# Weight rounding in place in five staging slots, GpSimd drains replaced by semaphore waits, a third B buffer, scale rows made by TensorE, and a running maximum of h by two operations a unit

**Profile.** The page is one execution under the profiler, slowest core; times in us unless marked ns, Lnnn a source line. Parts: engine busy times, 40 slices in busy tenths (PEclk is TensorE's granted clock), DMA queues, the critical chain, the costliest instruction groups (busy, mean ns, idle before and its releaser), DMA issues.

```text
span 2217.1 us, 27940 instructions; the slowest of 8 cores (2198.3 to 2217.1 us)
## 1 busy us (share of the span) xinstructions
PE 1990.3 (90%) x9318; PEld 954.4 (43%) x9318; DVE 1430.6 (65%) x1474; ACT 989.0 (45%) x979; POOL 486.4 (22%) x439
## 2 busy tenths in 40 slices
PE   3785999999999999999999696988699999899998
PEld 3774444444444444444444232433244444344443
DVE  6995332335898976666645344668767776577775
ACT  3894775653222246664644233542243433234341
POOL 0000001000333433223304556453001011110111
PEclk8876899999999999999999899999899999899999
DMA  9997999996999989998978665878875656946561
GB/s 304 319 339 210 292 323 317 327 301 192 281 289 289 316 250 308 275 291 248 300 250 265 214 201 181 310 178 163 135 232 186 225 194 197 299 164 226 195 213 58
DMA packets 155898, 546.40 MB, mean 246 GB/s; under 512 B 22636, under 2 KB 67692, under 8 KB 119436
## 3 DMA queue, kind: packets, MB, share of 16 engines
q1 hardware_dynamic: 57212, 371.92, 53.3%
q0 software_dynamic: 29936, 88.79, 14.2%
q10 hardware_dynamic: 68608, 83.91, 11.8%
HBM read 448.96 MB, written 95.57 MB: 246 GB/s over the span
## 4 chain that ended last, share of the span: by engine, by line
PE 45%; DMA 18%; issue 11%; DVE 10%; DVEq 5%; POOL 4%; ACT 3%; POOLq 2%; SPq 1%; ACTq 1%
PE ps L871 26%; PE ps L910 15%; DMA at<-bc_scr 5%; DMA stg<-w1B 3%; DMA a_scr<-at 3%; PE ps L968 2%; DVE stg L1122 2%; DMA stg<-h_scr 2%; DMA at<-a_scr 2%; DVEq L1171 2%; DMA stg<-w2B 2%; POOL at L746 1%; DVE hm L1262 1%; POOLq L748 1%; POOL ev L678 1%
## 5 line engine op out<-in xcount | busy, mean ns | idle before, releaser
L871 PE MATMUL ps<-qx,wq 128*128 128x512 bf16 x5632 | 1247.2, 385 | 70.1 <-DVE at L1238 60.3
L871 PEld LDWEIGHTS ps<-qx,wq 128*128 128x128 fp8e4 x5632 | 555.5, 99 | 761.2 <-issue 120.6
L1400 ACT ACTIVATE stg<-stg,th 128x2048 int16<-128x2048 f32 x132 | 262.6, 1997 | 254.8 <-DVE at L1095 85.5
L910 PE MATMUL ps<-at,qx 128*128 128x512 fp8e4 x1056 | 240.8, 385 | 36.3 <-ACT at L1574 36.3
L1393 ACT ACTIVATE stg<-stg 128x2048 f32<-128x2048 f32 x120 | 228.8, 1912 | 83.2 <-DMA stg<-w1B 35.0
L1504 ACT ACTIVATE at<-at,th 128x512 f32<-128x512 f32 x176 | 126.1, 716 | 310.0 <-DVE at L1238 307.3
L1250 DVE TENSOR_TENSOR at<-ps,at 128x512 f32<-128x512 f32 x176 | 119.1, 687 | 209.8 <-ACT at L1504 138.5
L1122 DVE TENSOR_TENSOR stg<-stg,ev 128x1536 int16<-128x1536 f32 (+1 forms) x120 | 192.1, 1621 | 65.0 <-DMA stg<-h_scr 60.4
L1238 DVE TENSOR_TENSOR at<-ps,at 128x512 f32<-128x512 f32 x128 | 87.9, 688 | 194.2 <-PE ps L871 108.6
L910 PEld LDWEIGHTS ps<-at,qx 128*128 128x128 f16 x1056 | 103.5, 99 | 173.2 <-issue 58.7
L1262 DVE TENSOR_REDUCE hm<-at 128x256 f32<-128x1024 f32 x80 | 154.4, 1930 | 6.6
(11 more groups left out here) (165 smaller groups left out, 1907.5 us busy)
## 6 DMA issues: line engine op xcount, KB each, us to landing
stg<-w2B SPq DMA_DIRECT2D x88, 1024.0 KB, 9.8
stg<-w1B SPq DMA_DIRECT2D x84, 1024.0 KB, 12.7
stg<-w3B SPq DMA_DIRECT2D x84, 1024.0 KB, 12.0
stg<-h_scr SPq DMA_DIRECT2D x60, 768.0 KB, 6.1
h_scr<-at ACTq DMA_DIRECT2D x176, 256.0 KB, 9.7
stg<-h_scr SPq DMA_DIRECT2D x60, 640.0 KB, 6.0
at<-bc_scr POOLq DMA_DIRECT2D x64, 384.0 KB, 10.9
a_scr<-at ACTq DMA_DIRECT2D x72, 256.0 KB, 22.6
```

The lines of the kernel that those rows point to most:

```text
L871: return pe.matmul(bank(u)[:], wq_s((m, hb))[:, j:j + 128], qx[:, o:o + 512], start=(c == 0), stop=(c == NCC - 1))
L910: ins = pe.matmul(ps_t[:], lhs[:, c, :], rhs[:, c * 512:(c + 1) * 512], start=(first and c == 0), stop=(last and c == KH - 1), skip_group_ ...
L1400: sc.activation(i16_s(n), stg_s(p), AF.Copy, scale=wscale(PIECES[p][1])).then_inc(s_pc, 1)
```

**Timings so far.**

- time, 3 executions: 2228.66, 2242.96, 2261.44 us (median 2242.96)
- profiled execution: 2218.67 us, span 2217.1 us (slowest core; the 8 cores 2198.3 to 2217.1)
- granted clock of the cores: 0.947 to 0.960
- busy in the span: PE 1990.3 us (90%), DVE 1430.6 (65%), ACT 989.0 (45%), POOL 486.4 (22%)
- data moved: 546.40 MB, mean 246 GB/s
- 128x512 multiply from PSUM, DVE L1250: 687 ns, 176 times
- maximum of four units, DVE L1262: 1930 ns, 80 times
- merging that maximum, DVE L1265: 433 ns, 80 times
- 128x512 scalar-tensor-tensor, DVE L1174: 751 ns, 64 times

**Reference program.**

```python
h = jax.nn.silu(bitlinear(x, w1)) * bitlinear(x, w3)
return bitlinear(h, w2)
...
xn = _layernorm(x, axis=-1)
s = _L0_attn_ref(xn, ...)
g = _silu(_L0_ffn_ref(xn, w1, w2, w3))
x = x + s * g
```

**Patch.** Staging has five slots and no separate rounding buffers: ScalarE rounds a piece to int16 into the first half of its own slot, and the slot is loaded again once VectorE has clipped it. The first 80 units rotate over six PSUM banks in place of four. The GpSimd drains in the w2 sums become waits on semaphores of the operation that is needed. B has three buffers in the scan and dA two. The row of x scales and the rows of h scales, which went through DRAM, are made by TensorE from diagonal matrices and ones. The running maximum is updated after each b unit by two operations on 128x512. Some w2 pieces are clipped earlier, and the order of some work in the last block and in the rounds of products changes.

```diff
-NSTG = 4
+NSTG = 5
 HL = L // 2
-NB = 4
+NB = 6
+NBB = 4
 NG = 8
...
                 _put(_w, _qr.pop(0))
             else:
-                for _ in range(2 if _t in (12, 14) else 1):
+                for _ in range(2 if _t % 2 else 1):
                     _put(_w, _ql.pop(0))
-        elif _t < 9:
+        elif _t < 7:
             for _ in range(2 if _t in (1, 3, 5) else 1):
                 _put(_w, _ql.pop(0))
...
 T2_AT = [[] for _ in range(NT)]
-for _o in range(KH // 2):
-    T2_AT[5 + _o * 7 // 11 if _o < 8 else _o + 2].append(_o)
+for _t, _o in zip((4, 5, 5, 6, 7, 7, 8, 9, 9, 10, 11), range(KH // 2)):
+    T2_AT[_t].append(_o)
 T4_AT = [[] for _ in range(NT)]
-T4_AT[13] = [0]
-T4_AT[14] = [1]
-T4_AT[15] = [2]
+for _t, _o in zip((12, 13, 13, 14, 15), range(5)):
+    T4_AT[_t].append(_o)
 HQ_AT = [[] for _ in range(NT)]
-for _n, _t in enumerate((10, 11, 11, 12, 13, 13, 14, 14)):
+for _n, _t in enumerate((9, 9, 10, 11, 12, 13, 14, 14)):
     HQ_AT[_t].append(_n)
 HV_AT = [[] for _ in range(NT + 1)]
-for _n, _t in enumerate((11, 12, 12, 13, 14, 14, 15, 15)):
+for _n, _t in enumerate((10, 10, 11, 12, 13, 14, 15, 15)):
     HV_AT[_t].append(_n)
-T_AT = [[0], [1, 2], [3], [4], [5, 6], [], [7], [8], [9], [], [10], [], [], [], [], []]
...
-    stg = SB("stg", (128, (NSTG + 1) * 2048))
+    stg = SB("stg", (128, NSTG * 2048))
...
-    pro = stg[:, NSTG * 2048:(NSTG + 1) * 2048]
+    pro = sh[:, 512:1024]
...
-    i16_s = lambda n: pro[:, (n % 2) * 1024:(n % 2 + 1) * 1024].bitcast(I16)
+    stgi = lambda p: stg_s(p)[:, 0:1024].bitcast(I16)
...
-    dA = lambda s: at[0:D, (16 * KB, 20 * KB, 12 * KB)[s % 3]:][:, 0:HL]
-    Bn = lambda s: at[0:D, (32 * KB, 4 * KB)[s % 2]:][:, 0:HL]
+    dA = lambda s: at[0:D, (16 * KB, 20 * KB)[s % 2]:][:, 0:HL]
+    Bn = lambda s: at[0:D, (32 * KB, 4 * KB, 12 * KB)[s % 3]:][:, 0:HL]
...
+    sxd = at[:, 16 * KB:24 * KB]
...
-    bank = lambda i: ps[i % NB]
+    bno = lambda i: i % NB if i < U2B else i % NBB
+    bank = lambda i: ps[bno(i)]
...
+        k = max([j for j in range(max(0, i - 8), min(i, NU)) if bno(j) == bno(i)], default=-1)
...
             if o in VSUM:
                 sy.wait_ge(s_vs, VSUM[o] + 1)
+            elif o in QORD:
+                sy.wait_ge(s_q2, QORD[o] + 1)
             else:
                 sy.wait_ge(s_pc, PASS_DONE[o])
...
-        g.dma_start(out=dr["sx_scr"][0].rearrange("(t p) -> p t", p=128), in_=sxi[:],
-                    allow_slow_non_contiguous=True).then_inc(s_sxs, 16)
-        g.wait_ge(s_sxs, 16)
-        g.wait_ge(s_zt, 4 * NT)
-        g.dma_start(out=sxe, in_=dr["sx_scr"][0:1, :].to_broadcast([128, L])
-                    ).then_inc(s_sxl, 16)
...
+        for t in range(NT):
+            g.tensor_single_scalar(sxd[:, t * 128:(t + 1) * 128], ident[:], sxi[:, t:t + 1],
+                                   ALU.mult).then_inc(s_sxs, 1)
...
+            if s >= 3:
+                g.wait_ge(s_yp, s - 2)
+            g.dma_start(out=Bn(s), in_=dr["bc_scr"][:, n:n + 1, hf(s)]
+                        .to_broadcast([REP, D // REP, HL])).then_inc(s_bl[s % 3], 16)
+
+        def load_c(s):
+            n = s % NST
             if s >= 2:
-                g.wait_ge(s_yp, s - 1)
                 g.wait_ge(s_ya, s - 1)
-            g.dma_start(out=Bn(s), in_=dr["bc_scr"][:, n:n + 1, hf(s)]
...
-                g.drain()
+                g.wait_ge(s_t1, o + 1)
                 g.tensor_tensor(MT3[:, c], MB22[:, c], MT3[:, c], ALU.subtract, saturate=False
                                 ).then_inc(s_t3, 1)
...
-        def row_out(j):
-            c = slice(j * 512, (j + 1) * 512)
-            g.wait_ge(s_hc, j + 1)
-            g.dma_start(out=dr["hq_scr"][0, c].rearrange("(t p) -> p t", p=128),
-                        in_=hsq[:, 4 * j:4 * j + 4],
-                        allow_slow_non_contiguous=True).then_inc(s_hqs, 16)
-            g.wait_ge(s_hqs, 16 * (j + 1))
-            g.wait_ge(s_av, AORD[("a", NHB - 1, 4 * j + 3)] + 1)
-            g.dma_start(out=ev[:, c], in_=dr["hq_scr"][0:1, c].to_broadcast([128, 512])
-                        ).then_inc(s_row, 16)
...
-                g.dma_start(out=ev[:], in_=dr["sx_scr"][0:1, :].to_broadcast([128, L])
-                            ).then_inc(s_rx, 16)
+                g.tensor_copy(ev[:], sxe).then_inc(s_rx, 1)
...
-                    g.tensor_tensor(f(4), f(1), f(0), ALU.subtract, saturate=False)
-                    g.drain()
+                    g.tensor_tensor(f(4), f(1), f(0), ALU.subtract, saturate=False
+                                    ).then_inc(s_tr, 1)
+                    g.wait_ge(s_tr, 3 * r + 1)
+                    g.tensor_tensor(f(5), f(3), f(4), ALU.subtract, saturate=False
+                                    ).then_inc(s_tr, 1)
                     g.tensor_tensor(f(1), f(3), f(1), ALU.subtract, saturate=False)
-                    g.tensor_tensor(f(5), f(3), f(4), ALU.subtract, saturate=False)
-                    g.drain()
+                    g.wait_ge(s_tr, 3 * r + 2)
                     g.tensor_tensor(f(6), f(2), f(5), ALU.subtract, saturate=False
                                     ).then_inc(s_tr, 1)
-                    g.wait_ge(s_tr, r + 1)
+                    g.wait_ge(s_tr, 3 * r + 3)
...
+        for t in range(NT):
+            pe.wait_ge(s_sxs, t + 1)
+            ins = pe.matmul(ps[t // 4][:, t % 4 * 128:(t % 4 + 1) * 128], onesm[:],
+                            sxd[:, t * 128:(t + 1) * 128], start=True, stop=True)
+            if t % 4 == 3:
+                ins.then_inc(s_sxm, 1)
         pe.wait_ge(s_u, 1)
+        pe.wait_ge(s_sxl, 4)
...
+
+        def row_turn(j):
+            pe.wait_ge(s_dg, j + 1)
+            for a in range(4):
+                ins = pe.matmul(ps[4 + j][:, a * 128:(a + 1) * 128], onesm[:],
+                                Mc[:, a * 128:(a + 1) * 128], start=True, stop=True)
+            ins.then_inc(s_rt, 1)
...
-            if kind == "a" and hb == NHB - 1 and t in (4, 8, 12):
+            if kind == "a" and hb == NHB - 1 and t in (5, 9, 13):
                 max_turn(t // 4 - 1)
+            if kind == "b" and hb == NHB - 1 and t in (6, 10, 14):
+                row_turn(t // 4 - 1)
...
-            pe.wait_ge(s_hv, hdone(q))
+            pe.wait_ge(s_hv, hdone(q) - NHC // 2)
...
             product(Y, A(q, 0, 0), MB11)
+            pe.wait_ge(s_hv, hdone(q))
             if q == 0:
...
-                max_turn(3)
...
             if q == 0:
+                max_turn(3)
...
             if q == 0:
+                row_turn(3)
...
             if q == 0:
-                pe.wait_ge(s_hc, 4)
+                pe.wait_ge(s_row, 4)
...
-            v.tensor_scalar(dst, i16_s(n) if dst.shape[-1] == 2048 else i16_s(n).rearrange(
-                "p (b c) -> p b c", b=4), -1.0, 1.0, ALU.max, ALU.min, saturate=False
+            src = stgi(p)
+            if m == "2" and p not in RIGHT:
+                src = src.rearrange("p (b c) -> p b c", b=4)
+            v.tensor_scalar(dst, src, -1.0, 1.0, ALU.max, ALU.min, saturate=False
                             ).then_inc(s_q2, 1)
...
                                    ).then_inc(s_hc, 1)
+            v.drain()
+            for a in range(4):
+                ins = v.tensor_single_scalar(Mc[:, a * 128:(a + 1) * 128], ident[:],
+                                             hsq[:, 4 * j + a:4 * j + a + 1], ALU.mult)
+            ins.then_inc(s_dg, 1)
...
-            v.wait_ge(s_row, 16 * (P // 2 + 1))
+            v.wait_ge(s_row, P // 2 + 1)
...
+                v.wait_ge(s_hv, hdone(q) - NHC // 2)
                 if q >= 1:
                     v.wait_ge(s_mf, 7 * (q - 1) + P7)
                 v.tensor_tensor(SX2, A(q, 0, 0), A(q, 1, 0), ALU.subtract)
+                v.wait_ge(s_hv, hdone(q))
                 v.drain()
                 v.tensor_tensor(A(q, 1, 0), A(q, 1, 0), A(q, 1, 1), ALU.add).then_inc(s_s0, 1)
...
                 v.tensor_tensor(gs(g), bank(u)[:], gs(g), ALU.mult).then_inc(s_eb, 1)
-                if t % 4 == 3:
+                v.drain()
+                mx = ps[4 + t // 4]
+                if hb == W3FIRST and t % 4 == 0:
+                    v.scalar_tensor_tensor(mx[:], gs(g), -1.0, gs(g), ALU.mult, ALU.max
+                                           ).then_inc(s_hm, 1)
+                else:
+                    v.scalar_tensor_tensor(mx[:], gs(g), -1.0, mx[:], ALU.mult, ALU.max)
                     v.drain()
-                    h4 = sh[:, g % NG // 4 * 2048:(g % NG // 4 + 1) * 2048].rearrange(
-                        "p (a b) -> p b a", a=4)
-                    for e in range(2):
-                        c = slice(e * 256, (e + 1) * 256)
-                        mx = ps[4 + t // 4][:, c]
-                        if hb == W3FIRST:
-                            ins = v.tensor_reduce(mx, h4[:, c, :], AXX, ALU.max,
-                                                  apply_absolute_value=True)
-                        else:
```

(125 more changed lines are left out.)

**After the run.** The edit saved 6.3% of the run time.

| | before | changed |
|---|---|---|
| executions | 2228.66, 2242.96, 2261.44 (2474.4) us | 2089.91, 2095.05, 2095.3, 2095.71 us |
| median | 2252.2 us (2242.96 of the first three) | 2095.18 us |
| ratio | | 0.9366, 95% interval 0.9309 to 0.9423 |
| profiled execution, span of its slowest core | 2217.1 us | 2088.4 us |
| granted clock of the cores | 0.947 to 0.960 | 0.964 to 0.979 |

The kernel is 6.3% faster, some 140 us, where 83 were forecast.

The account below looks back on a forecast made before the run. TensorE was taken to bound the kernel nearly everywhere, the change paying where it stands still. Terms: 50+20+13+3-8 = 78 us, from 2243 to 2165, stated as 2160 us, 8 times in 10 between 2115 and 2215.

Parts of the forecast that it names:

- the end of the units: 1500 to 1620 us: h scales' DRAM trips go, first product starts on half the casts; 20 us gained of 120.
- the rounds: Rounds of products: copy after the third product comes ahead of a cast; 13 of 25.2 us of waits gained.
- the maximum: b units, 700 to 790 us: 0.35 us more a unit brings VectorE to its limit; 8 us lost.
- The w2 stretch: 1200 to 1400 us: semaphore wait replaces GpSimd's drain, a piece falls from 11.1 to about 7 us; 50 us gained.
- The rival that did not come: Store's descriptors still hold up GpSimd's sums; with saturated VectorE, about 2260 us; slower by over 2%: 0.04.
- the third B buffer, the row of x scales and the six banks: Three B buffers, scale rows at the start and six banks: 3 us gained together.

**Why the prediction was wrong.**

The direction was right and the size was not: 83 us were forecast, about 140 came. The main cause is the one that was named, the drain behind each store of the w2 blocks (a drain is an instruction at which an engine waits for work that it has given out before); it is the largest part of the gain but under half of it. With the drains of the w2 sums put back alone, the changed kernel took 2160.5 us in place of 2095.2; with them replaced alone in the kernel before, it came to 0.9742 of its time, 57 us. Two steps of the prediction failed: the end of the units and the rounds were counted at 33 us and gave 53, and the maximum was counted as a loss of 8 us and was a gain.

| part | forecast | by undoing it alone, times | mean span of eight cores |
|---|---|---|---|
| drains in the w2 sums | 50 | 65 | 64 |
| h scale rows made by TensorE | with the start on half of the casts 20 | 30 | 30 |
| order of the rounds, start on half of the casts | 13 | 25 | 25 |
| maximum by two operations a unit | -8 | 6 to 24 | 11 |
| slots rounded in place, earlier w2 pieces | 0 | 12 | 7 |

The profiled executions show where the time went. The stretches run between VectorE's evictions of b units (the 1st, 80th, 132nd, 161st and 176th); each time is the mean of eight cores in one execution:

| stretch | before | changed | with one part undone |
|---|---|---|---|
| start, to the first b unit | 518.7 | 513.5 | |
| the 80 b units | 273.5 | 276.2 | old maximum 273.6; others 272.8 to 275.3 |
| a and b units, to the w2 stretch | 373.0 | 361.0 | old maximum 368.9; others 360.8 to 361.4 |
| w2 stretch | 264.1 | 207.4 | drains back 268.1; four slots and rounding pair 202.4 |
| last units | 136.3 | 114.3 | rows through DRAM 127.1; four slots and rounding pair 127.0; drains back 121.2 |
| rounds and the end | 641.5 | 610.2 | old order 635.4; rows through DRAM 628.8 |

The spans fell by 125 us in all, the parts add up to 137, and the start is in none of them: so some parts overlap, above all in the last units, where three of them claim 33 us and 22 were gained.

Point by point:

- **The w2 stretch: right mechanism, sized a little low.** It was said that from 1200 to 1400 us GpSimd's drain, 5.1 us a piece, held up VectorE by the store and TensorE by VectorE, and that 50 of the 65 us lost there would come back. All came back: 825 matmuls in 179 us at a granted clock of 1.00, where 627 had taken 200 us at 0.91, and the stretch got 57 us shorter. The discount was for a next wait that would take over, and none did. ScalarE's long waits for VectorE looked like one, but with the drains alone replaced TensorE was busy 200 of 200 us while they went on.
- **The rival that did not come.** It was feared that the drain waited for the store's descriptors, and that these would hold up the sums as well. The Trainium skill, page "DMA: Bandwidth & Descriptors", section "SWDGE vs HWDGE vs iDMA", says that for a DMA issued from GpSimd its own cores compute the descriptors in software. The traces show that the drain's wait was another: behind each of the 168 stores that a further piece follows, in the kernel before, the sum that the drain held up began 0.17 or 0.18 us after the store had landed, 4 to 11 us behind its issue. Without the drain a sum starts at once behind the issue and takes its 1.1 us, and a piece passes in 7.3 us in place of 11.1.
- **The end of the units: the step that failed.** The trips of the h scales through DRAM were counted within 20 us, with no charge for the traffic beside them. With the rows back through DRAM alone the kernel lost some 30 us: a 2 KB store took 23.7 us, and the loads of h beside it 20 us in place of 5 to 6, so VectorE and, behind it, the first rounds waited for h. While one such store was under way and its row not yet being loaded, loads of h took 14.6 to 18.5 us; so it is the store that slows them. The trace of the kernel before had it: from 1540 to 1580 us the loads of h took 14.6 to 17.7 us to land, and the DMA engines were mostly busy at a mean of 145 GB/s. "DMA: Bandwidth & Descriptors" in the Trainium skill, section "Rules for kernel authors", says that a last dimension that isn't contiguous lowers to one descriptor per element. The 23.7 us for 2 KB, 512 elements of 4 bytes, are in line with that; no row shows the descriptors, nor how they slow their neighbours. The start on half of the casts is the smaller part: with it undone the first product waited 6.7 us for a cast in place of 1.9.
- **The rounds: a size taken too low.** Of 25.2 us of waits for a copy, 13 were counted. The copy stood behind a cast that waited for VectorE, 1.3 us in nearly every round, and that went. Of the 15 distances from one round's final matmuls to the next, 11 fell from 38.14 to 36.67 us, together 16 us, and the one where the second set of w2 blocks begins from 49.9 to 46.9. With the old order and the start on all casts back, the kernel took 2120.5 us, 25 more.
- **The maximum: the mechanism was wrong.** The sum of VectorE's work was nearly right: two operations at 0.70 us against 1.18 us a unit, and from 520 to 700 us VectorE went from 148.22 to 158.87 us busy. But TensorE was busy all 180 us both times, and the 80 b units took no longer than the spread between kernels with either form. The forecast weighed VectorE's share. What counts is the longest stretch in which it can't evict a bank: the old form put 4.7 us of it behind every fourth unit, up to 7.3 us of waiting for TensorE when a scan came behind it, and the new form is spread. With the old maximum back the a and b units ahead of the w2 stretch, most of them with scans, took 8 us longer, and the kernel 2101 and 2114 us.
- **Left out of the sum.** Rounding in place was given nothing; undone with the places of the w2 pieces that go with it, it cost 12 us by the times. The last units got 13 us longer, the w2 stretch 5 us shorter. What the third B buffer, the row of x scales and the six banks do, counted at 3 us, was not tried alone. The start got 5 us shorter, and of the 12 us gained in the a and b units ahead of the w2 stretch 4 are left beside the maximum. In the scans VectorE had waited 10.9 us for GpSimd between 800 and 1030 us, and this wait is gone from its rows.

**What to carry to other kernels.**

Don't put a GpSimd drain behind a DMA that GpSimd has issued: here it waited until the DMA had landed. Let GpSimd wait on the semaphore of the one operation that it needs. When a profile shows DMA engines busy at a fraction of their usual GB/s, look for a transfer of scattered small elements, and charge it with the delay of all that runs beside it; TensorE can turn a column into a row, with a diagonal and ones. Judge an engine that serves TensorE by its longest block of work between two evictions, not by its busy share, and a wait that recurs in a loop by its number of rounds.
